# Giving a 4-row bf16 matmul all 128 contraction rows in an attention stage

## What was changed

The tile of ones and the tile `shift` get 128 partitions in place of 4 (`BLOCKS1`). GpSimd fills all of `shift` with zeros at the start of the stage, and VectorE still writes its 4 rows. The matmul takes all 128 rows of both, so that its weights are 128x128 and 124 rows of what it streams are zero. Two waits count the added fill.

```diff
-        ones_bf = sb("a1_ones_bf", [BLOCKS1, P], BF16)
+        ones_bf = sb("a1_ones_bf", [P, P], BF16)
...
-        shift = sb("a1_shift", [BLOCKS1, SHIFTS1, BLOCKS1, P], BF16)
+        shift = sb("a1_shift", [P, SHIFTS1, BLOCKS1, P], BF16)
...
                 nc.gpsimd.memset(ones_bf[:, :], 1.0).then_inc(s_const, 1)
+                nc.gpsimd.memset(shift[:, :, :, :], 0.0).then_inc(s_const, 1)
...
-                pe.wait_ge(s_const, 5)
+                pe.wait_ge(s_const, 6)
...
-                dve.wait_ge(s_const, 5)
+                dve.wait_ge(s_const, 6)
...
-                        nc.vector.tensor_tensor(shift[:, n % SHIFTS1, :, :], negT.unsqueeze(1).to_broadcast(wide),
+                        nc.vector.tensor_tensor(shift[0:BLOCKS1, n % SHIFTS1, :, :], negT.unsqueeze(1).to_broadcast(wide),
```

## What the kernel has to compute

```python
q, k, v = (proj(wq), proj(wk), proj(wv))
scores = jnp.einsum('bhqd,bhkd->bhqk', q, k) * scale
scores = jnp.where(causal, scores, -jnp.inf)
probs = jax.nn.softmax(scores, axis=-1)
out = jnp.einsum('bhqk,bhkd->bhqd', probs, v)
```

## Baseline

| what | number |
|---|---|
| median time of the runs | 791.12 us |
| profiled execution, slowest core | span 788.4 us (cores 781.1 to 788.4) |
| TensorE matmul busy | 708.2 us, 90% of the span |
| VectorE, ScalarE, GpSimd busy | 498.9, 451.3, 273.4 us |
| shift products, first to last start | 72, at 545.2 to 722.1 us |
| ScalarE's exponentials waiting for the shift product | 110.3 us, 56 times |

### Its profile

The page is one execution under the profiler, slowest core; times in us unless marked ns, Lnnn a source line. Parts: engine busy times, 40 slices in busy tenths (PEclk is TensorE's granted clock), DMA queues, the critical chain, the costliest instruction groups (busy, mean ns, idle before and its releaser), DMA issues. The chain is left out here.

```text
span 788.4 us, 10725 instructions; the slowest of 8 cores (781.1 to 788.4 us)
## 1 busy us (share of the span) xinstructions
PE 708.2 (90%) x3560; PEld 476.4 (60%) x3560; DVE 498.9 (63%) x1220; ACT 451.3 (57%) x870; POOL 273.4 (35%) x288
## 2 busy tenths in 40 slices
PE   5696999999999884999999999977899999999796
PEld 1564555656666544787778778755455455445585
DVE  5078667857899636778888888675556554221323
ACT  2643478568566664899999999763122222222552
POOL 5000223322334442224444344220144464554252
PEclk9868899999999996899999999976799999999899
DMA  4211000200200002300001000027000000000000
GB/s 92 54 21 34 0 1 1 55 2 2 54 2 1 2 2 77 91 4 26 31 30 32 31 30 1 1 84 264 1 0 1 0 1 0 1 0 1 1 0 8
DMA packets 11562, 20.50 MB, mean 26 GB/s; under 512 B 882, under 2 KB 6388, under 8 KB 10996
## 3 DMA queue, kind: packets, MB, share of 16 engines
q1 hardware_dynamic: 11508, 19.82, 9.1%
HBM read 15.49 MB, written 0.13 MB: 20 GB/s over the span
## 5 line engine op out<-in xcount | busy, mean ns | idle before, releaser
L599 DVE CUSTOM_DVE_ANT_0 ps<-ps,const 128x384 f32<-128x384 f32 (+1 forms) x256 | 133.5, 563 | 33.8 <-PE ps L450 32.9
L1005 DVE TENSOR_TENSOR f_hid_lo<-f_hid,f_hid_hi 128x512 fp32r<-128x512 f32 x128 | 128.4, 1036 | 32.8 <-ACT f_hid_hi L975 32.8
L559 ACT ACTIVATE a_probs<-ps 128x384 f32<-128x384 f32 (+1 forms) x256 | 109.3, 482 | 68.4 <-PE ps L468 67.4
L1395 ACT ACTIVATE a_probs<-ps 128x512 f32<-128x512 f32 x72 | 41.3, 573 | 142.1 <-PE ps L1329 110.3
L1265 POOL TENSOR_TENSOR a_total<-a_total,a_probs 128x512 f32<-128x512 f32 (+1 forms) x64 | 77.3, 1207 | 80.0 <-ACT a_probs L1395 79.8
L468 PE MATMUL ps<-a_q_st,a_k_own 128*128 128x384 f32 (+1 forms) x256 | 93.6, 387 | 5.0 <-DVE a_row_max L599 5.0
L450 PE MATMUL ps<-a_k_own,a_q_st 128*128 128x384 f32 (+1 forms) x256 | 89.8, 373 | 9.2 <-DMA a_k_own<-a_k_st 4.3
L970 ACT ACTIVATE f_hid<-ps,f_w 128x512 f32<-128x512 f32 x128 | 86.4, 675 | 5.2 <-PE ps L801 3.9
L390 POOL TENSOR_SCALAR_AFFINE_SELECT a_probs<-a_probs 128x512 f32<-128x512 f32 x60 | 39.6, 660 | 135.0 <-ACT a_probs L559 135.0
L881 POOL TENSOR_TENSOR f_yT<-f_yT,f_gated 128x512 f32<-128x512 f32 x32 | 43.2, 1351 | 123.7 <-DVE f_gated L1017 123.7
L975 ACT ACTIVATE f_hid_hi<-f_hid 128x512 fp32r<-128x512 f32 x128 | 81.0, 633 | 6.0
(11 more groups left out here) (219 smaller groups left out, 1391.1 us busy)
## 6 DMA issues: line engine op xcount, KB each, us to landing
f_w<-in_ffn SPq DMA_DIRECT2D x2, 3328.0 KB, 20.0
f_w<-in_ffn SPq DMA_DIRECT2D x8, 578.5 KB, 3.9
a_k_own<-a_k_st SPq DMA_DIRECT2D x16, 256.0 KB, 4.1
x<-in_x SPq DMA_DIRECT2D x4, 256.0 KB, 7.7
const<-in_const SPq DMA_DIRECT2D x1, 557.5 KB
a_wq<-in_wq SPq DMA_DIRECT2D x1, 512.0 KB, 9.5
a_wk<-in_wk SPq DMA_DIRECT2D x1, 512.0 KB, 10.6
a_wv<-in_wv SPq DMA_DIRECT2D x1, 512.0 KB, 10.4
```

The source lines that it names most:

```text
L559: nc.scalar.activation(probs[:, (g * T + kb) % PB0, a, cols], ps[:, score_bank(u), cols], ACT.Exp, scale=SCALE0).then_inc(s_exp, 1)
L599: nc.vector.tensor_tensor_reduce(out=sc, in0=sc, in1=chip.const[:, CONST_MASK + (lo - t + 1) * P:CONST_MASK + (hi_t - t + 2) * P], scale=1 ...
L1005: nc.vector.tensor_tensor(hid_lo[:, k, f, :], hid[:, k, f, :], hid_hi[:, k, f, :].bitcast(F32), ALU.subtract).then_inc(s_lo, 1)
```

## On the chip

Run time went down by 2.4%.

The changed kernel takes 772.74 us (772.22 to 773.08) against 791.32 us of the kernel before on the same chip: a ratio of 0.976, interval 0.9747 to 0.9773, or 18.6 us less. Runs in which one die was disturbed are left out of every comparison here. The time lies in the range of the prediction, but the gain is more than twice the 8.6 us that it named.

A forecast was written before the change was run, and what follows sets the result against it. The prediction took TensorE to bound the stage. It summed exit 6.5 plus a third of the entry 2.4 minus longer loads 0.5 to 8.4 us saved, and forecast 782.5 us, range 771 to 791.5.

The forecast's parts named there:

- TensorE bounds the stage and no other engine takes the gain back: Between 640 and 660 us TensorE is busy 19.83 of 20 us, so the saving is hardly damped.
- The gap on the way in: From the last full-row product to the shift's load: 0.10 us exposed, perhaps due to bf16 weights; a third counted, 2.4 us.
- another bf16 load that waits behind issue: The full-row bf16 load of line 1307, waiting 3.1 us over 20 loads, made the saving on entry doubtful.
- The gap on the way out: From the shift's load to the load after it: 0.09 us exposed, counted whole over 72 units, 6.5 us.
- the 13.7 us that the forecast called the most to be had: Entry and exit gaps together, 72 x 0.19 us, if the four-row shape keeps both loads from running ahead.
- The granted clock stays out of the sum, and in the worst case falls: 128 live rows might halve the clock for ten microseconds of work: 801.6 us; slower had chance 0.08.
- A full-row load is longer by 7 ns: The shift's load takes 98 instead of 91 ns in 72 units, costing 0.5 us.
- the added fill costs nothing: GpSimd's fill runs ahead of the stage beside work that takes longer, so it adds no time.
- neither load starts while the product before it runs: Around the shift product, starts 0.33 and 0.32 us apart, against 0.23 between full-row products, were read as exposed loads.

## Looking back

### Why the prediction was too small

The main cause of the 18.6 us is that a matmul over 4 rows between full-row matmuls kept the weight loads on both sides of it from running beside a product, on the engine that bounds the stage. The 4-row product, called the shift product here and its weight load the shift's load, stands once in each of the 72 units (score tiles) of the stage. With 64 rows in it the kernel took 791.11 us, as before (ratio 0.9992, 0.9981 to 1.0003); with 68 rows it took 774.33 us (0.9767, 0.9744 to 0.979), as with 128. The product streams the same columns in all of them. The Trainium skill (TensorEngine Tiling (Array Packing), Tiling Modes, "Key Properties") says: "Changing tiling mode (not just tile) drains the TensorE"; among the available configurations it lists 32 and 64 rows beside the full 128. The traces agree: with 4 and 64 rows the load behind the shift product starts 0.32 us after the shift's, with 68 and 128 rows 0.01 us.

- *TensorE bounds the stage and no other engine takes the gain back.* Held in the main. The last 60 units went from 137.1 to 124.1 us at granted clock 1.00. A little was lost to VectorE: four of these units became longer by 0.25 to 0.30 us, as TensorE waits longer there for VectorE's row maxima. A unit without a product for these maxima saves 0.27 us (2.06 to 1.79); the average is 0.22 us (13.0 us over 59 intervals).
- *The gap on the way in, 0.10 us, is mostly the change of type from fp32r to bf16, so a third of it counts.* This step failed. The whole gap went, 0.09 us a unit or 6.5 us over 72 where the forecast counted 2.4: the shift's load comes 0.24 us after the last fp32r product started, about the spacing of any two full-row products, with the types as they were. The evidence taken for the doubt, another bf16 load that waits behind issue, had nothing to do with it: that load still waits 3.2 us over 20 times.
- *The gap on the way out is 0.09 us.* This term was mis-sized; where an f32 product follows it measured 0.19 us, the shift's load to the load of the second fp32r product going from 1.28 to 1.09 us. The forecast counted how late the next load begins, and not how long it is. What a unit pays is the length of the two loads that no longer run beside a product: 91 ns for the shift's and 193 ns for the f32 load behind it, 0.28 us, against the 0.27 measured; where a bf16 load of 95 ns follows instead, a unit saves about 0.19 us. Both lengths stood in the trace of before. So the 13.7 us that the forecast called the most to be had was no bound: 59 units gave 13.0, which makes 15.9 for 72.
- *The granted clock stays out of the sum, and in the worst case falls.* This was put at nothing, and it gave time back. Of the 18.6 us, 72 x 0.22 = 15.9 us are the gaps, taken at the average of the last 60 units; the other 2.7 us fit the first 12 units, where the clock is at its half level for less long. On the mean of the cores these took 39.15 us before and 34.35 after, 4.8 us less. With full rows in the first 12 units alone they took 33.67, and the kernel took 0.83% less (0.54 to 1.12), 6.6 us, where 12 gaps are worth 2.6 us.
- *A full-row load is longer by 7 ns, and the added fill costs nothing.* Held, and the first did not matter: the load takes 96 in place of 91 ns and now runs beside a product. The run with 64 rows has the fill and both waits, and its time is that of before.

The sum of 8.4 us (the forecast of 782.5 us has 8.6) thus missed on three terms, the way in, the way out and the clock; that the time still lay in the range is owed to the width of the range. The forecast's reading that neither load starts while the product before it runs is right of the streaming, not of the records: there the product is still in flight for 0.07 us when the shift's load begins (646.88 and 0.40 long, against 647.21).

The clock's share goes with the gaps, not with the number of live rows: by the clock records of one execution each, the mean time of a core at the half level between 536 and 580 us is 19.0 us in the kernel before and 18.3 us with 64 rows, but 13.5 us with 68 rows, 11.8 us with 128, and 10.2 us with full rows in the first 12 units alone. What it is worth can be estimated from cores of one kernel, which do the same work: in the changed kernel one core spent 3.0 us of the first 12 units at the half level and took 32.2 us for them, another 10.3 and 35.1, so 0.4 us for each such microsecond. From before to after the mean of the cores falls from 15.04 to 8.35 us in these units, which makes about 2.7 of the 4.8 us. Why the clock comes back sooner without the gaps stays open.

### What to carry to other kernels

Look for a matmul over few contraction rows between full-row ones on a TensorE that never idles, and compare the starts of the weight loads on either side with those between two full products: if they come late, padding the small one with zero rows beyond 64 costs no column and closes both gaps, here 0.22 us each time on average. As a first estimate, count the lengths of the two loads that don't run beside a product. Where padding is not to be had, put small products next to one another: a 4-row load started 0.01 us after the 4-row load before it, beside that one's product, so that the two together paid the switch once.

### What the runs showed of the hardware

- The step lies between 64 and 68 contraction rows: 791.11 and 774.33 us, with nothing gained from 4 to 64 and nothing lost from 128 to 68 that these runs can tell.
- Two 4-row products back to back cost next to nothing more than one of the same columns (2.08 us a unit in place of 2.06, and 137.4 us in place of 137.1 for the last 60 units): the second's weight load starts 0.01 us after the first's.
- The price of a switch is the length of the loads that it leaves uncovered: 0.27 us a unit where loads of 91 and 193 ns are concerned, about 0.19 us with 91 and 95 ns.
- Small gaps at the start of a stage can be paid twice, in themselves and in the clock. On core 3 the kernel before ran 560 to 570 us at a mean granted clock of 0.83, between its levels of 1.2 and 2.4 GHz, after it had already been at the upper one, and the fall came while TensorE waited 2.0 us for row maxima; with full rows in the first 12 units alone the same window stands at 1.00.
